# Cross-attention with a gated feed-forward on one core: two weight loads and four loads of normalised rows placed at other steps of the SyncE queue

## The chip, the cores and the metric

The kernel runs on one core of one Trainium2 chip. The metric is the device time of one execution in microseconds (us); lower is better. The time before is 431.15 us, the median of three executions.

## The reference

Eight batches of 128 rows of 512 numbers are normalised and attend to a context of the same shape, in 16 heads that are each split into four groups (m) of 8 columns with a softmax of their own. Then a feed-forward block with a hidden width of 1376 follows. Both parts are added to their inputs.

```python
def interfere(x):
    return x + 0.1 * amp[0] * jnp.einsum('bhsdi,hij->bhsdj', x, interference)
scores = jnp.einsum('bhqdm,bhkdm->bhqkm', qh, kh) / math.sqrt(dk)
weights = jax.nn.softmax(scores, axis=3)
out = jnp.einsum('bhqkm,bhkdm->bhqdm', weights, vh)
...
up = jnp.einsum('td,fd->tf', xf, W_up)
gate = jax.nn.silu(jnp.einsum('td,fd->tf', xf, W_gate))
y = jnp.einsum('tf,df->td', gate * up, W_down)
...
x = x + attention(layernorm(x), ctx_4096)
x = x + feed_forward(layernorm(x))
```

## The kernel before

**Steps.** The program is a list of numbered steps. Every engine walks through the same list and does its own share of each step in order; semaphores tie the engines together. Steps 0 to 63 are the attention: step g computes the scores of one pair of heads (batch g // 8) for their maxima (L952 on TensorE, reduced by VectorE at L759), and in the same loop the transposed scores of the pair of five steps earlier (L961), which ScalarE turns into exponentials (L590). TensorE may start step g only when VectorE has reduced the scores of step g - 1 and ScalarE has taken the exponentials of step g - 1, because the banks are used again. After the scores come the products of probabilities and values (L984), in six of every eight steps, and then the jobs that `plan()` placed at the step: projections (L887, `projection`), transposes, and parts of the feed-forward.

**Splits.** Products in float32 are made from a high and a low part. ScalarE copies the high part, VectorE subtracts it to get the low part. For the weights of feed-forward block j these are the jobs `("ffw", j, k)`: ScalarE at L568 (gH, uH, dH), VectorE at L720 (gL, uL, dL). `SPLITS` gives their steps: block 0 at 53, 55 and 56, block 1 at 57, 58 and 59. Both engines work in strict order: ScalarE waits at a split until all three transfers of its block are in, and VectorE waits at its own half until ScalarE's is done.

```python
def split_weights_high(j, k):
    ...
    act.wait_ge(ffw_in[j % 2], 48 * (j // 2 + 1))
    act.activation((gH, uH, dH)[k][j][0:rows, 0:cols], fin[j % 2][k][0:rows, 0:cols], ACT.Copy
```

**SyncE.** Nearly all large transfers are issued by SyncE, in the order of the steps, and inside a step in the order of `WITHIN`; `ffw_load` and `x2_load` aren't in that list and so stand last in their step, `x2_load` ahead of `ffw_load`. Nothing ties SyncE to the steps but the waits of its transfers. Per batch it writes the stacked projections of K and Q to `stack_scratch` (L442: two transfers of kqH, one of kqL), waits until they have landed, and reads them back as one transfer of 1024 KB (L454, `Kst` or `Qst`). For the last batch, 7, these are the stack of Q at step 45 with its load at 47, and the stack of K at step 49 with its load at 51; both are first used at step 56.

```python
if j[0] == "stack_load":
    ...
    sp.wait_ge(stack_written[w], 16 * PARTS * (b + 1))
    ...
    sp.dma_start(st[:, :, :, :].rearrange("p u m t -> p (u m t)").bitcast(F32),
```

`load_weights(j)` (L412, L414) brings the three weight pieces of block j, 256 KB each, into one of two sets of buffers `fin`. For blocks 0 and 1 it has no wait that can hold it at these steps. `load_x2(b)` (L420) brings the normalised rows of batch b, high and low part, 256 KB each, back from scratch, after they were written there (L470; batches 0, 1, 2 and 3 at steps 24, 32, 40 and 48). All four batches of the first half are first used with gH and gL of block 0 by the first half of `gate` 0, at step 55 (L887, x2H and gH). SyncE also loads the rows x again (L463, `xres`) and writes x1 (L466, for batch 4 at step 51).

**GpSimd's queue.** After every second step a small job "shift" transposes the maxima; ScalarE copies them (L555, `nmT`) and GpSimd issues two transfers of 8 KB each (L546, `Qst<-nmT`) that put them into the rows of Q used by the second product. The shift of batch 6, part 0 is placed at step 50 and its result is needed by TensorE at step 53; part 1 is placed at step 52 and needed at step 55.

Of the kernel before, what the change touches and what calls it, by code (L numbers as in the profile page):

```python
# [65 lines left out]

UP = ((59, 60), (63, 64), (68,), (71,), (74,))

LOADS = (49, 52, 57, 60, 67, 69, 73)

SPLITS = ((53, 55, 56), (57, 58, 59), (60, 65, 66), (66, 67, 68), (70, 71, 72), (75, 75, 75), (76, 76, 76))

X2_LOADS = (45, 45, 45, 50)


def slot(b):
# [14 lines left out]
def plan():  # L91
# [3 lines left out]
    def place(step, *job):  # L95
        at.setdefault(max(step, FIRST), []).append(job)
# [15 lines left out]
    for b in range(B):  # L112
# [18 lines left out]
        for name in ("xres", "oT", "half_out", "out", "resid", "x1", "stats2", "norm2", "x2T", "x2"):  # L131
            if b < B - 1:
                place(t + RESULTS[name], name, b)
            elif name != "half_out":
                place(t + LAST[name], name, b)
    for b, g in enumerate(X2_LOADS):
        place(g, "x2_load", b)
    for j, g in enumerate(LOADS):
        place(g, "ffw_load", j)
# [990 lines left out]
```

## Time and profile before

| | |
|---|---|
| three executions | 430.1, 431.15 and 431.75 us |
| profiled execution, its own time | 432.98 us |
| its span, first to last instruction | 431.2 us |
| time outside the span | 1.78 us |
| TensorE busy | 408.7 us of the span (95%) |
| VectorE, ScalarE, GpSimd busy | 259.9, 170.3 and 57.0 us |
| mean granted clock of TensorE | 0.995 |

Times in the profile are counted from the first instruction of the span. PE is TensorE's matmuls, PEld its weight loads, DVE VectorE, ACT ScalarE, POOL GpSimd, SPq the queue of SyncE. An engine's idle time is put down to what released it. Steps have no marks in the profile; step 53 begins with the scores (L952) that start at 203.33 us, step 54 at 207.57 us and step 55 at 210.39 us, as the jobs behind them show (the projections of V of batch 7 in steps 53 and 54).

### The profile page before, as it was taken

To read this page: it belongs to the slowest core of one execution; us is meant where nothing else is said; L and a number is where in the kernel's file an instruction comes from. 1 tells how busy PE (TensorE), PEld (TensorE's weight loads), DVE (VectorE), ACT (ScalarE), POOL (GpSimd) and SP (SyncE) were. 2 spreads that over 40 slices of the span, in tenths; PEclk is the share of its full clock that TensorE was granted. 3 is DMA by queue.
4 is the path that set the end of the run, shared out by engine and by line. 5 is a ranking of instruction groups with operands and counts; after the bars stand their busy time and mean duration, and the time that the engine had idled before them with its cause. 6 is when DMAs were issued, how large, how long until landed. Compare 5 with 4: busy or idle time off the path is not lost. (4 is left out here: it accounts for less than half of the span.)

```text
span 431.2 us, 9142 instructions
## 1 busy us (share of the span) xinstructions
PE 408.7 (95%) x3614; PEld 319.4 (74%) x3614; DVE 259.9 (60%) x515; ACT 170.3 (39%) x374; POOL 57.0 (13%) x97
## 2 busy tenths in 40 slices
PE   7978999999999999997998999999999999999996
PEld 7965676777777777675766778688878888888875
DVE  2753887888988888878788566744522224222212
ACT  1533246555655555464565654333311111111110
POOL 2402322221221231222122100000000000000000
PEclk9999999999999999999899999999999999999999
DMA  8976775766686576499543143494030005000002
GB/s 210 351 208 232 220 249 176 227 197 204 220 247 196 141 238 233 144 342 305 180 135 87 68 113 133 150 340 127 1 98 0 0 2 192 5 0 0 2 0 97
DMA packets 64370, 65.44 MB, mean 152 GB/s; under 512 B 7000, under 2 KB 50008, under 8 KB 62264
## 3 DMA queue, kind: packets, MB, share of 16 engines
q1 hardware_dynamic: 61176, 64.30, 46.5%
q0 software_dynamic: 2048, 0.54, 0.6%
q8 instruction: 29, 0.48, 0.5%
q10 hardware_dynamic: 1104, 0.02, 0.1%
q14 instruction: 13, 0.11, 0.1%
HBM read 43.20 MB, written 22.02 MB: 151 GB/s over the span
## 5 line engine op out<-in xcount | busy, mean ns | idle before, releaser
L590 ACT ACTIVATE PT<-PS 128x512 f32<-128x512 f32 x128 | 69.5, 595 | 72.5 <-PE PS L961 70.6
L759 DVE TENSOR_REDUCE mx<-PS 128x4 f32<-128x512 f32 x128 | 82.1, 683 | 22.7 <-PE PS L952 22.4
L546 POOL DMA_DIRECT2D Qst<-nmT x64 | 36.9, 580 | 154.0 <-ACT nmT L555 153.8
L952 PEld LDWEIGHTS PS<-Kst,Qst 24*128 24x128 f32 x512 | 33.6, 186 | 26.3 <-issue 21.3
L736 DVE SCALAR_TENSOR_TENSOR cin<-xin,PS 128x512 f32<-128x512 f32 (+1 forms) x22 | 15.1, 687 | 58.9 <-ACT xin L575 58.8
L952 PE MATMUL PS<-Kst,Qst 24*128 24x128 f32 x512 | 42.5, 284 | 2.9 <-DMA Qst<-nmT 1.6
L961 PE MATMUL PS<-Qst,Kst 26*128 26x128 f32 x512 | 42.5, 284 | 0.0
L575 ACT ACTIVATE xin<-PS 128x512 f32<-128x512 f32 (+1 forms) x22 | 13.2, 598 | 65.9 <-PE PS L887 63.9
L984 PE MATMUL PS<-PT,Vpad 128*32 128x128 f32 x1024 | 37.9, 277 | 0.4 <-ACT reg L597 0.4
L887 PE MATMUL PS<-x2H,gH 128*128 128x512 f32 (+1 forms) x88 | 35.1, 399 | 1.4 <-DVE kq L744 1.1
L961 PEld LDWEIGHTS PS<-Qst,Kst 26*128 26x128 f32 x512 | 33.5, 186 | 1.8 <-issue 1.8
L887 PE MATMUL PS<-x2H,uH 128*128 128x512 f32 (+1 forms) x88 | 34.9, 396 | 0.0
L887 PE MATMUL PS<-x2H,gL 128*128 128x512 f32 (+1 forms) x88 | 34.4, 391 | 0.0
L887 PE MATMUL PS<-x2H,uL 128*128 128x512 f32 (+1 forms) x88 | 34.4, 390 | 0.0
L887 PE MATMUL PS<-x2L,gH 128*128 128x512 f32 (+1 forms) x88 | 34.4, 390 | 0.0
L887 PE MATMUL PS<-x2L,uH 128*128 128x512 f32 (+1 forms) x88 | 34.3, 390 | 0.0
L744 DVE SCALAR_TENSOR_TENSOR kq<-cin,PS 128x512 f32<-128x512 f32 (+1 forms) x22 | 15.1, 686 | 25.6 <-PE PS L887 25.2
L887 PE MATMUL PS<-WH,cH 128*128 128x512 f32 x64 | 28.1, 438 | 1.2 <-DVE cL L715 1.2
L984 PEld LDWEIGHTS PS<-PT,Vpad 128*32 128x32 f32 x1024 | 25.0, 109 | 4.3 <-ACT reg L597 0.7
L887 PE MATMUL PS<-WH,cL 128*128 128x512 f32 x64 | 25.7, 402 | 0.0
L887 PE MATMUL PS<-WL,cH 128*128 128x512 f32 x64 | 25.6, 400 | 0.0
L887 PEld LDWEIGHTS PS<-x2H,gH 128*128 128x128 f32 (+1 forms) x88 | 16.3, 185 | 5.9 <-DVE kq L744 1.4
(125 smaller groups left out, 783.7 us busy)
## 6 DMA issues: line engine op xcount, KB each, us to landing
stack_scratch<-kqH SPq DMA_DIRECT2D x32, 256.0 KB, 2.9
Kst<-stack_scratch SPq DMA_DIRECT2D x8, 1024.0 KB, 5.5
Qst<-stack_scratch SPq DMA_DIRECT2D x8, 1024.0 KB, 5.0
stack_scratch<-kqL SPq DMA_DIRECT2D x16, 256.0 KB, 3.2
fin<-in_WgT_dram SPq DMA_DIRECT2D x10, 256.0 KB, 3.2
fin<-in_WuT_dram SPq DMA_DIRECT2D x10, 256.0 KB, 4.2
fin<-in_WdT_dram SPq DMA_DIRECT2D x10, 256.0 KB, 4.5
xin<-in_x_dram SPq DMA_DIRECT2D x8, 256.0 KB, 6.0
```

The costliest lines, as they stand in the source:

```text
L546: pool.dma_start(Qst[slot(j[1])][RROWS + p:P:SLOT, u, :, :].bitcast(F32), nmT[q % 2][4 * M * p:4 * M * (p + 1), :].bitcast(F32)).then_inc( ...
L575: act.activation(th[0:mj, :], PS[0:mj, GUBANK[n][0], :], ACT.Tanh, scale=0.5).then_inc(th_ready, 1)
L590: act.activation(PT[e % PTN][:, k, :, :], PS[:, 2 + k, :].rearrange("p (c t) -> p c t", c=4), ACT.Exp, scale=DK ** -0.5).then_inc(exp_read ...
L736: dve.scalar_tensor_tensor(out=hu[0:mj, :], in0=th[0:mj, :], scalar=1.0, in1=PS[0:mj, GUBANK[n][0], :], op0=ALU.add, op1=ALU.mult).then_in ...
L744: dve.scalar_tensor_tensor(out=hf[0:mj, :], in0=hu[0:mj, :], scalar=0.5, in1=PS[0:mj, GUBANK[n][1], :], op0=ALU.mult, op1=ALU.mult).then_i ...
L759: dve.tensor_reduce(mx[:, 2 * i + k, :], PS[:, k, :].rearrange("p (m t) -> p m t", m=M), AX.X, ALU.max, negate=True).then_inc(max_ready, 1)
L887: last = pe.matmul(out_, lhs(l, i), rhs(r, i), start=(i == k == 0), stop=(i == n - 1 and k == 2))
L952: last = pe.matmul(PS[:, h, m * S:m * S + S], Q[SLOT * q:SLOT * q + RROWS, u, m, :], K[SLOT * q:SLOT * q + RROWS, u, m, :], start=True, st ...
L961: last = pe.matmul(PS[:, 2 + h, m * S:m * S + S], K[SLOT * q:SLOT * q + SROWS, u, m, :], Q[SLOT * q:SLOT * q + SROWS, u, m, :], start=True ...
L984: last = pe.matmul(PS[32 * m:32 * m + 32, 4, 0:S], Vpad[b % 2][:, h, m, :], PT[v % PTN][:, h % 2, m, :], start=(h % PER == 0), stop=(h == ...
```

## The change

Two tuples of step numbers change. The weights of blocks 0 and 1 are loaded at steps 51 and 54 and no longer at 49 and 52. The normalised rows of batches 0 to 3 are loaded at steps 45, 47, 48 and 53 and no longer at 45, 45, 45 and 50.

```diff
-LOADS = (49, 52, 57, 60, 67, 69, 73)
+LOADS = (51, 54, 57, 60, 67, 69, 73)
...
-X2_LOADS = (45, 45, 45, 50)
+X2_LOADS = (45, 47, 48, 53)
```

SyncE's order of issue around it, before: stack Q 7, rows 0, 1, 2, load Q 7, xres 4, write rows 3, stack K 7, weights 0, rows 3, load K 7, x1 4, weights 1. After: stack Q 7, rows 0, load Q 7, xres 4, rows 1, write rows 3, rows 2, stack K 7, load K 7, x1 4, weights 0, rows 3, weights 1. The same transfers are made with the same sizes. No wait is added or taken away in the program text; the splits, the matmuls and all buffers stay where they are.

## Rows read from the trace of the kernel before

**Rows 1.** The page: span, TensorE's busy time, the chain by engine.

```profile
span 431.2 us, 9142 instructions
...
PE 408.7 (95%) x3614; PEld 319.4 (74%) x3614; DVE 259.9 (60%) x515; ACT 170.3 (39%) x374; POOL 57.0 (13%) x97
...
PE 35%; DVE 1%; issue 0%
```

**Rows 2.** Who waited for whom, TensorE: total us, times, longest us.

```profile
PE PS L952 <- DMA Qst<-nmT: 1.6, 1, 1.6
```

**Rows 3.** Windows: us, busy us of each engine, granted clock, DMA share, GB/s.

```profile
200.00:204.00 4.00, 1.99 (x41) 1.64 (x45) 3.48 (x10) 1.52 (x5) 1.31 (x3) 1.00 1.10 340
204.00:208.00 4.00, 4.00 (x38) 2.77 (x42) 2.54 (x6) 1.77 (x4) 0.39 (x1) 0.60 1.01 347
```

**Rows 4.** TensorE in order of time, 203 to 211 us: start, us, instruction, idle before.

```profile
203.33 0.33 PE L952 MATMUL PS<-Kst,Qst 24*128 24x128 f32 x2 [1.59 <-DMA Qst<-nmT]
...
204.72 0.78 PE L887 MATMUL PS<-WH,cH 128*128 128x512 f32 x1
...
207.57 0.47 PE L952 MATMUL PS<-Kst,Qst 24*128 24x128 f32 x2
...
208.84 0.48 PE L887 MATMUL PS<-WH,cH 128*128 128x512 f32 x1
...
210.39 0.33 PE L952 MATMUL PS<-Kst,Qst 24*128 24x128 f32 x2
```

**Rows 5.** VectorE in order of time, steps 52 to 54.

```profile
201.12 1.29 DVE L759 TENSOR_REDUCE mx<-PS 128x4 f32<-128x512 f32 x2 [0.34 <-PE PS L952]
...
204.31 1.28 DVE L759 TENSOR_REDUCE mx<-PS 128x4 f32<-128x512 f32 x2
...
205.92 0.68 DVE L720 TENSOR_TENSOR gL<-fin,gH 128x512 fp32r<-128x512 f32 x1
208.55 1.29 DVE L759 TENSOR_REDUCE mx<-PS 128x4 f32<-128x512 f32 x2 [1.95 <-PE PS L952]
```

**Rows 6.** ScalarE in order of time, steps 53 and 54.

```profile
204.07 1.08 ACT L590 ACTIVATE PT<-PS 128x512 f32<-128x512 f32 x2 [1.69 <-PE PS L961]
...
205.20 0.64 ACT L568 ACTIVATE gH<-fin 128x512 fp32r<-128x512 f32 x1
208.59 1.09 ACT L590 ACTIVATE PT<-PS 128x512 f32<-128x512 f32 x2 [2.75 <-PE PS L961]
```

**Rows 7.** SyncE's queue in order of time, 195 to 205 us.

```profile
195.74 0.56 SPq L442 DMA_DIRECT2D stack_scratch<-kqL  x1
196.34 0.75 SPq L412 DMA_DIRECT2D fin<-in_WgT_dram  x1
...
199.75 0.41 SPq L454 DMA_DIRECT2D Kst<-stack_scratch  x1
...
202.56 2.32 SPq L414 DMA_DIRECT2D fin<-in_WdT_dram  x1
```

**Rows 8.** The page's DMA issues, all of the run: count, KB each, median us to landing.

```profile
Kst<-stack_scratch SPq DMA_DIRECT2D x8, 1024.0 KB, 5.5
...
stack_scratch<-kqL SPq DMA_DIRECT2D x16, 256.0 KB, 3.2
```

**Rows 9.** DMA issues of single short windows, at 195.7, 198.2, 199.7 and 202.6 us.

```profile
stack_scratch<-kqL SPq DMA_DIRECT2D x1, 256.0 KB, 4.0
...
fin<-in_WdT_dram SPq DMA_DIRECT2D x1, 256.0 KB, 5.7
Qst<-nmT POOLq DMA_DIRECT2D x2, 8.0 KB, 4.3
...
Kst<-stack_scratch SPq DMA_DIRECT2D x1, 1024.0 KB, 8.2
...
fin<-in_WdT_dram SPq DMA_DIRECT2D x1, 256.0 KB, 8.2
Qst<-nmT POOLq DMA_DIRECT2D x2, 8.0 KB, 5.2
```

## The prediction

> **What bounds the kernel now.** I read the page first: TensorE is busy 95% of the span and almost the whole chain that ended last is its own work [rows 1]. So a moved transfer can only gain where TensorE waits for one, or lose where it makes a new wait. The list of waits gives one such place in the whole run: once, for 1.6 us, TensorE waited for the small transfer `Qst<-nmT` [rows 2]. TensorE's own order of time puts it at the start of step 53, where the engine was idle from 201.74 to 203.33 us [rows 4]. The windows around it show what else happens: the DMA engines are fully busy from 200 to 208 us at about 340 GB/s, and the granted clock is 0.60 in the four microseconds after the wait [rows 3]; the matmuls of the projection that starts at 204.72 run at the lower of the two levels, 1.2 GHz. Then I read VectorE and ScalarE in the same steps [rows 5, 6], to see what would hold TensorE next, and SyncE's queue with the landing times [rows 7, 8, 9], which is where the change is made.
>
> **What the moved loads do to the DMA engines.** The transfers around steps 45 to 54 are the same, so nothing is saved in bytes, and each still costs SyncE its 0.4 to 0.8 us of issuing, more where the rings are full (2.32) [rows 7]. Only the order changes. Now the weights of block 0 (three transfers) and the rows of batch 3 (two) are issued from 196.34 us on, while SyncE would otherwise wait for the stack of K to land: kqL, issued at 195.74, takes 4.0 us and the load of K goes out at 199.75 [rows 7, 9]. The 1.25 MB in between therefore cost SyncE nothing, but they fill the rings in which the two `Qst<-nmT` transfers of step 50 travel; these take 4.3 us on average, where part 1's (5.2 us, step 52) isn't needed before step 55 [rows 9].
>
> *Part 1, the wait at step 53 goes.* After the change the rings hold only the K stack's writes when the small transfers are issued. They should take clearly less than 4.3 us and be in before 202.4. What is late next is VectorE: its maxima of step 52 start at 201.12 and take 1.29 us [rows 5], so with about 0.04 us of release step 53 can begin at 202.45 in place of 203.33. That is 0.88 us. An idle stretch of 0.7 us is left, and I expect no fall of the clock behind it. The projection before step 54 then takes as long as the one that starts at 208.84 and ends at step 55, 1.55 us, in place of 204.72 to 207.57, 2.85 us: 1.30 us saved. From 202.45 TensorE would reach step 54 at 202.45 + (204.72 - 203.33) + 1.55 = 205.39; VectorE's maxima of step 53, which VectorE reaches only after other work at 204.31, end at 205.59 [rows 5], so step 54 begins at 205.63. Step 54 itself took 2.82 us with the first scores still at the low clock; six small matmul pairs less slow give about 0.28 back, so 2.54. Step 55 could begin at 205.63 + 2.54 = 208.17, against 210.39 before: **-2.2 us**, if nothing new is late.
>
> *Part 2, block 0's weights come late.* They now stand behind the load of K and the write of x1. ScalarE wants them as much earlier as the step begins earlier, at 205.20 - 0.88 = 204.3 [rows 6]. Their landing is worked out so: kqL issued at 195.74, plus 3.2, the median of its sixteen [rows 8], since no weights crowd it (4.0 before [rows 9]): K load at 198.95. K's landing, median 5.5 [rows 8]: 204.45. Behind K the rings deliver in order: before, K landed at 199.75 + 8.2 = 207.95 and the last piece of the next block at 202.56 + 8.2 = 210.76 [rows 7, 9], so x1 and three weight pieces (1.05 MB) took 2.81 us, or 373 GB/s. The same four transfers stand behind K again: 204.45 + 2.8 = **207.25 us**.
>
> ScalarE sits at gH until then, with the exponentials of step 54 queued behind it; VectorE sits at gL, with the maxima of step 54 queued behind that. TensorE waits for both before step 55. From landing: gH 0.64 [rows 6], gL 0.68, maxima 1.29 [rows 5] and about 0.1 of release, 2.7 us. Step 55 begins at 207.25 + 2.7 = 209.95. The exponentials alone would be done near 209.0 (gH, then 1.09), so VectorE decides. Against 210.39 that leaves **-0.44 us** of the 2.2.
>
> *Part 3, the clock.* TensorE would have done step 54 at 208.17 and idle until 209.95: 1.8 us, where 1.59 us was followed by a fall [rows 4]. I expect the fall again, now behind step 55, and take for it what one projection lost, **+1.30 us** (the half of `gate` 0 in step 55 has the same six matmuls). Its bounds: zero, if the fall doesn't come, and 1.6, with the 0.28 of scores beside it.
>
> *Part 4, the rest.* The rows of batch 3 now land behind block 0, 0.5 MB at 373 GB/s, 1.4 us: 208.7, and their first use lies behind the scores and value products of step 55, 1.39 us in step 53 [rows 4], at 211.3 or, with part 1's gain whole, at 209.5: hidden by the wait for block 0 itself. Block 1 lands about 2.1 us later still, near 211; its first split is at step 57, two steps of 2.8 to 4.2 us [rows 4] behind the start of 55, which hide it. The small transfers of step 52 travel in full rings as before, 5.2 us from 202.7 and 203.2, done by 208.4, under the new start of 55. Spreading rows 0 to 2 over steps 45 to 48 lets the load of Q go out earlier, and Q isn't used before step 56; the traffic of 183 to 195 us stays the same total, and the writes of K's stack could be later by what the rings run dry, under 1 us, which is the other end of kqL's 3.2 (4.0: +0.8).
>
> **Sum.** -0.88 (wait), -1.30 (slow projection), +0.24 (VectorE holds step 54 from 205.39 to 205.63), -0.28 (slow scores), +1.78 (new wait ahead of step 55, 208.17 to 209.95), +1.30 (the clock falls behind it) = +0.86 us. In the profiled execution's own time that is 432.98 + 0.86 = 433.8; the three executions shown have a median of 431.15, which gives **432.0 us**. Whether a given one of them had the fall of the clock can't be seen; their spread of 1.65 us is the size of one.
>
> **Rivals.**
> - *A wait moves from step 53 to step 55, clock falls* (the forecast): 432.0, from 431.2 to 433.0 with K's load 0.8 us earlier or later. Chance 0.48.
> - *The same, and the clock doesn't fall*: -0.44, 430.7. For it: one idle stretch of 1.8 us is hardly longer than the 1.59, and there TensorE had been busy for only 1.99 of four microseconds [rows 3], where after the change the steps around the pause are full. 0.24.
> - *The weights land in time*, by 205.5: the whole -2.2, 428.95. It needs K and what is behind it faster by 1.7 us. Against it: the load of K has a median of 5.5 [rows 8]. For it: the last piece is issued near 202.0 (K's issue at 198.95, then x1, which waits for VectorE's sum near 199.2, and two pieces of 0.75 us or more [rows 7]), and 256 KB in quiet rings take 3.2 [rows 8], which is 205.2. The Trainium skill (DMA: Bandwidth & Descriptors, "Anatomy of one DMA — SWDGE (gpsimd) path") fits a transfer as about 2.0 us plus its bytes at 436 GB/s, a fit for the GpSimd path. By it the K load, x1 and block 0, 2.1 MB, would take 6.8 us from 198.95, an estimate of 205.8, and step 55 would begin at 208.5, a gain of 1.9 us; the row's 373 GB/s and 5.5 us speak against. Chance 0.16.
> - *Slower, by a late last weight piece*: it is issued near 202.0, behind K, x1 and two others; if it takes the 8.2 us that block 1's took [rows 9], it lands at 210.2, step 55 begins at 212.9, +2.5, and the fall adds 1.3: 435.0. From a landing of 208.6 on (step 55 at 211.3, +0.9, with the fall +2.2) the kernel is slower by over 0.5%. Against it: then the rings held 1.25 MB of other loads ahead. 0.12.
>
> **How the numbers follow.** About 0.5%, 2.15 us, is what a measurement of this kernel can tell from no change: 429.0 to 433.3. The first two cases lie inside it but for the upper edge of the first; the third lies across its lower end, half of it outside; the last is outside. Faster 0.09, same 0.76, slower 0.15. The range takes in the clean gain's edge and half the way to the late piece: 429.2 to 433.7.
>
> **What would show it.** In the changed kernel's trace: TensorE's wait for `Qst<-nmT` gone, step 53 beginning 0.9 us earlier with full clock in the V projections; the load of K issued near 199 and landing near 204.5; ScalarE idle ahead of gH until about 207.2, released by `fin`; VectorE idle ahead of gL; TensorE idle for nearly 2 us ahead of step 55, and a granted clock of 0.5 shortly after. The prediction is wrong if block 0 lands before 205.5 (then a clean gain), if the small transfers are still late at step 53, or if a wait appears that isn't named here, such as in the steps 48 to 51.

## The result, and the profile after

The changed kernel takes 436.32 us (four executions, 435.74 to 437.78) against 431.45 us before (four, 430.1 to 431.94): ratio 1.0115, 95% interval 1.0087 to 1.0143. It is slower by 1.1%, 4.9 us. The forecast was 432.0 with a range from 429.2 to 433.7. The profiled execution took 436.33 us with a span of 434.5.

The page of the changed kernel: the same work in a longer span; the chain is still TensorE's, and the clock line has a second dip, near the start, beside the one in mid-span [rows 1].

```profile
span 434.5 us, 9142 instructions
...
PE 408.4 (94%) x3614; PEld 319.3 (73%) x3614; DVE 260.4 (60%) x515; ACT 170.3 (39%) x374; POOL 57.0 (13%) x97
...
PEclk9989999999999999999899999999999999999999
...
PE 35%; DVE 1%; issue 0%
```

Who waited for whom in the changed kernel, TensorE and ScalarE. The wait for the small transfers [rows 2] is gone; a wait for VectorE's maxima, longest 3.9 us, and one of ScalarE for the weights, 5.1 us, have come.

```profile
PE PS L952 <- DVE mx L759: 5.8, 4, 3.9
```

```profile
ACT gH L568 <- DMA fin<-in_WdT_dram: 5.1, 1, 5.1
```

Windows of the changed kernel, as [rows 3]. From 200 to 204 us the DMA engines are less busy (0.61, before 1.10), then full for eight microseconds; TensorE does nearly nothing from 208 to 212, and behind that its clock is 0.57.

```profile
200.00:204.00 4.00, 2.91 (x62) 2.33 (x63) 3.49 (x10) 2.31 (x7) 1.36 (x3) 1.00 0.61 148
204.00:208.00 4.00, 3.89 (x37) 2.60 (x36) 1.88 (x5) 0.42 (x2) 0.34 (x1) 1.00 1.05 345
208.00:212.00 4.00, 0.22 (x1) 0.00 (x0) 1.78 (x3) 2.45 (x8) 0.26 (x1) 1.00 1.11 341
212.00:216.00 4.00, 3.84 (x47) 3.27 (x48) 3.06 (x10) 1.48 (x5) 0.93 (x2) 0.57 0.36 97
```

TensorE in order of time in the changed kernel, the starts of steps 53, 54, 55 and 56 and what is between, as [rows 4]. Step 53 begins 0.92 us earlier, step 54 2 us earlier, step 55 1.8 us later, step 56 3.3 us later.

```profile
202.41 0.33 PE L952 MATMUL PS<-Kst,Qst 24*128 24x128 f32 x2 [0.73 <-DVE mx L759]
...
205.59 0.33 PE L952 MATMUL PS<-Kst,Qst 24*128 24x128 f32 x2
...
212.16 0.33 PE L952 MATMUL PS<-Kst,Qst 24*128 24x128 f32 x2 [3.94 <-DVE mx L759]
...
212.90 1.51 PE L984 MATMUL PS<-PT,Vpad 128*32 128x128 f32 x24
...
217.30 0.33 PE L952 MATMUL PS<-Kst,Qst 24*128 24x128 f32 x2
```

ScalarE and VectorE of the changed kernel, as [rows 6] and [rows 5]: both stand in front of block 0's first split, and the exponentials and the maxima of step 54 come behind it.

```profile
204.13 0.28 ACT L597 ACTIVATE reg<-PS 128x128 f32<-128x128 f32 x1
209.55 0.63 ACT L568 ACTIVATE gH<-fin 128x512 fp32r<-128x512 f32 x1 [5.14 <-DMA fin<-in_WdT_dram]
210.09 1.07 ACT L590 ACTIVATE PT<-PS 128x512 f32<-128x512 f32 x2
```

```profile
205.78 0.17 DVE L769 TENSOR_TENSOR nm<-mx,nm 128x16 fp32r<-128x16 f32 x1
210.22 0.69 DVE L720 TENSOR_TENSOR gL<-fin,gH 128x512 fp32r<-128x512 f32 x1 [4.26 <-ACT gH L568]
210.82 1.28 DVE L759 TENSOR_REDUCE mx<-PS 128x4 f32<-128x512 f32 x2
```

SyncE's queue in the changed kernel, as [rows 7], and the landing times of short windows at 195.7, 197.7 to 198.3, 200.5 and 203.2 us, as [rows 9]. SyncE stands still from 196.2 to 200.5 us, until kqL has landed; the last piece of block 0 lands at 203.21 + 6.3 = 209.5.

```profile
195.68 0.51 SPq L442 DMA_DIRECT2D stack_scratch<-kqL  x1
200.51 0.33 SPq L454 DMA_DIRECT2D Kst<-stack_scratch  x1
...
201.37 0.43 SPq L412 DMA_DIRECT2D fin<-in_WgT_dram  x1
201.84 1.33 SPq L412 DMA_DIRECT2D fin<-in_WuT_dram  x1
203.21 0.96 SPq L414 DMA_DIRECT2D fin<-in_WdT_dram  x1
```

```profile
stack_scratch<-kqL SPq DMA_DIRECT2D x1, 256.0 KB, 4.8
...
Qst<-nmT POOLq DMA_DIRECT2D x2, 8.0 KB, 2.8
...
Kst<-stack_scratch SPq DMA_DIRECT2D x1, 1024.0 KB, 5.5
...
fin<-in_WdT_dram SPq DMA_DIRECT2D x1, 256.0 KB, 6.3
```

**Where 4.9 us come from.** The profiled executions differ by 3.3 us in the span, and all of it arises between steps 52 and 56: from the start of step 52 to that of step 56 it is 13.56 us before (200.41 to 213.97) and 16.93 us after (200.37 to 217.30). The rest of the 4.9 comes from the profiled execution of the kernel before, which is longer than its median. It had both a slow start (last section) and a fall of the clock at step 53, each worth about 1.6 us; its span was 431.2, and a median of 431.45 stands for a span of about 429.7. About half of the kernel's executions have no fall at all, as the runs below show.

### The profile page after: what moved, and what is told of

It reads as the page before. It is cut to its first block and busy times, and to the rows that moved or that the text cites. A ratio compares the mean times of both kernels' runs of the same rounds, so it can differ in the third digit from the quotient of the medians.

```text
span 434.5 us, 9142 instructions
## 1 busy us (share of the span) xinstructions
PE 408.4 (94%) x3614; PEld 319.3 (73%) x3614; DVE 260.4 (60%) x515; ACT 170.3 (39%) x374; POOL 57.0 (13%) x97
```

## The experiments

Each was timed in five rounds beside the kernel before on the same chip, with six to twelve executions each. The table gives the times, and the lengths of steps 52 to 55, from one start of TensorE's score matmuls to the next, so that what happens elsewhere in an execution doesn't blur the stretch. The lengths come from one profiled execution of each kernel, the medians from all.

| kernel | median us | ratio, 95% interval | 52 to 53 | 53 to 54 | 54 to 55 | 55 to 56 | sum |
|---|---|---|---|---|---|---|---|
| before, as profiled | 431.45 | | 2.92 | 4.24 | 2.82 | 3.58 | 13.56 |
| changed | 436.32 | 1.0115 (1.0087, 1.0143) | 2.04 | 3.18 | 6.57 | 5.14 | 16.93 |
| block 0 moved alone | 436.29 | 1.0109 (1.0079, 1.0139) | 2.05 | 3.18 | 6.47 | 6.46 | 18.16 |
| rows moved alone | 432.52 | 1.0031 (1.0012, 1.0050) | 2.05 | 3.17 | 3.19 | 5.08 | 13.49 |
| block 0 moved back | 431.51 | 1.0000 (0.9978, 1.0021) | 2.79 | 2.96 | 2.56 | 3.59 | 11.90 |
| first split at step 54 | 431.23 | 0.9993 (0.9971, 1.0015) | 2.04 | 3.17 | 2.81 | 3.82 | 11.84 |
| wait for the gate piece alone | 433.52 | 1.0043 (1.0022, 1.0064) | 2.04 | 3.18 | 5.55 | 5.18 | 15.95 |
| block 0 behind rows 3 | 437.02 | 1.0126 (1.0089, 1.0164) | 2.05 | 3.18 | 7.60 | 5.87 | 18.70 |
| rows 0 to 2 early | 434.05 | 1.0067 (1.0040, 1.0094) | 2.05 | 3.17 | 5.87 | 5.15 | 16.24 |
| both cures | 430.73 | 0.9998 (0.9973, 1.0024) | 2.04 | 3.18 | 3.56 | 6.50 | 15.28 |
| gate piece first | 430.00 | 0.9971 (0.9944, 0.9998) | 2.47 | 2.97 | 2.71 | 3.59 | 11.74 |
| gate piece first, again | 429.82 | 0.9984 (0.9964, 1.0004) | 2.05 | 3.18 | 3.20 | 3.59 | 12.02 |

### Which part of the change: block 0 alone

```diff
-LOADS = (49, 52, 57, 60, 67, 69, 73)
+LOADS = (51, 52, 57, 60, 67, 69, 73)
```

> Weights of block 0 at step 51 in place of 49, all else as before (weights of block 1 at 52, rows at 45, 45, 45, 50). Theory A, that the loss comes from block 0 landing late behind the load of K and holding ScalarE and VectorE in step 53: K issued near 199.8 with the rows of batch 3 ahead of it, block 0 landing near 209.3, step 55 beginning near 212, TensorE idle for over 3 us ahead of it and the clock falling behind: 435 to 437 us. Rival B, that the moved rows are what costs (they delay kqL by 0.8 us and stand behind block 0): this kernel stays at 431 to 433.

436.29 us: the whole loss with one number changed. TensorE stands for 3.85 us ahead of step 55 and ScalarE for 5.05 us ahead of gH. Behind that TensorE is busy without a pause, but nearly the whole of step 55 runs at the lower clock (granted 0.50 from 212 to 216 us), and the step takes 6.46 us, where the changed kernel's took 5.14.

```profile
208.35 0.63 ACT L568 ACTIVATE gH<-fin 128x512 fp32r<-128x512 f32 x1 [5.05 <-DMA fin<-in_WdT_dram]
```

```profile
201.30 0.33 PE L952 MATMUL PS<-Kst,Qst 24*128 24x128 f32 x2 [0.72 <-DVE mx L759]
...
210.95 0.47 PE L952 MATMUL PS<-Kst,Qst 24*128 24x128 f32 x2 [3.85 <-DVE mx L759]
```

Theory A holds, and rival B falls as the main cause.

### Which part: the rows alone

```diff
-X2_LOADS = (45, 45, 45, 50)
+X2_LOADS = (45, 47, 48, 53)
```

> Only the rows moved to steps 45, 47, 48 and 53, weights at 49 and 52 as before. Theory A: block 0 is issued at 196.3 and lands near 204, under the splits of step 53, so no wait there: 429.5 to 432.5 us, with TensorE's wait for the small transfer of step 50 smaller or the same. Rival B: 434 us or more. The rows of batch 3 stand behind block 1 here and land near 211, which may hold the first half of gate 0 by up to 1 us.

432.52 us, slower by 0.3%, at the upper edge of what was expected. There is no wait at gH. TensorE's wait for the small transfers of step 50 is gone too, although block 0 stands where it stood before: they took 3.6 us. Two other waits came: the rows of batch 3, now behind block 1, land at 204.86 + 6.5 = 211.4, and the first half of gate 0 begins at 211.44 with TensorE idle for 1.26 us; and the small transfers of step 52, which travel in full rings (5.4 us), hold step 55 for 0.56 us. The profile puts these two idle times down to ScalarE and to issue; the landings fit them to 0.1 us. And kqL, with block 0 issued right behind it in still full rings, took 6.4 us.

```profile
201.56 0.33 PE L952 MATMUL PS<-Kst,Qst 24*128 24x128 f32 x2 [0.72 <-DVE mx L759]
...
207.92 0.32 PE L952 MATMUL PS<-Kst,Qst 24*128 24x128 f32 x2 [0.56 <-issue]
...
211.44 0.47 PE L887 MATMUL PS<-x2H,gH 128*128 128x512 f32 x1 [1.26 <-ACT x2H L555]
```

### Block 0 back at its old step

```diff
-LOADS = (51, 54, 57, 60, 67, 69, 73)
+LOADS = (49, 54, 57, 60, 67, 69, 73)
```

(against the changed kernel)

> The changed kernel with only the weights of block 0 back at step 49 (block 1 at 54, rows at 45, 47, 48, 53). Theory A: the whole loss of the changed kernel goes: 429 to 432 us; the order between the two stacks is then kqL, block 0, load K, x1, rows 3, block 1. Rival B: it keeps 2 us or more of the loss, 433.5 to 436.

431.51 us, ratio 1.0000: the loss is gone. TensorE's wait for the small transfers of step 50 is back (they took 4.2 us), though the rows of batch 3 no longer travel with them. But SyncE's queue up to the load of K is the same here as with the rows moved alone, where they took 3.6 us and held nothing. Block 0 lengthens them, against 2.8 us in the changed kernel; whether TensorE then waits differs between two traces of the same order. This time the clock didn't fall behind it, and the step took 2.96 us, not 4.24:

```profile
201.83 0.33 PE L952 MATMUL PS<-Kst,Qst 24*128 24x128 f32 x2 [1.47 <-DMA Qst<-nmT]
```

### The split one step later

```diff
-SPLITS = ((53, 55, 56), (57, 58, 59),
+SPLITS = ((54, 55, 56), (57, 58, 59),
```

(against the changed kernel)

> The changed kernel with the first split of block 0 at step 54 in place of 53. Theory A says that what hurts is the place where the two engines stop: now the exponentials and maxima of step 54 go ahead of it, step 55 begins near 208.2, and the wait for 209.5 falls before step 56's work, with 2.8 us of cover gained. gL is ready near 211, the first half of gate 0 begins near then: step 56 near 213, 431 to 433.5 us. Rival C, that TensorE waits for the transfers anyway because gate 0 needs them at step 55: 435 us or more, no better than the changed kernel.

431.23 us. Nothing was moved in SyncE's queue, the weights land as late as before (gH begins at 209.29), and the whole loss is gone. So this lateness costs nothing by itself; what costs is which work stands behind the split in the two engines' order. ScalarE's wait is 1.44 us in place of 5.14, and TensorE's is 0.17.

```profile
209.29 0.63 ACT L568 ACTIVATE gH<-fin 128x512 fp32r<-128x512 f32 x1 [1.44 <-DMA fin<-in_WdT_dram]
```

```profile
208.53 0.33 PE L952 MATMUL PS<-Kst,Qst 24*128 24x128 f32 x2 [0.17 <-issue]
```

Rival C falls.

### Is the landing passed on one for one

Two kernels move only the landing that ScalarE waits for. The first, against the changed kernel, makes the first split wait for the gate piece alone, whose transfer now signals a semaphore of its own, `gate_in`:

```diff
-                act.wait_ge(ffw_in[j % 2], 48 * (j // 2 + 1))
+                if (j, k) == (0, 0):
+                    act.wait_ge(gate_in, 16)
+                else:
+                    act.wait_ge(ffw_in[j % 2], 48 * (j // 2 + 1) - 16 * (j % 2 == 0))
```

> The changed kernel, but the first split of block 0 waits only for the gate piece, the first of the three transfers, on a semaphore of its own. In the changed kernel that piece landed at 201.37 + 6.2 = 207.6, the last at 209.5. Theory A, the landing that ScalarE waits for sets step 55 one for one: TensorE's idle time ahead of step 55 falls from 3.9 to about 2.0 us and the time by 1.9: about 434.4 us. Rival D, that VectorE's own work or the clock holds step 55: under 0.5 us gained.

433.52 us, 2.8 us under the changed kernel, more than forecast. In its trace step 54 to 55 takes 5.55 us, 1.02 us less: there K's load went out at 199.16 and the gate piece landed at 200.01 + 6.6 = 206.6, 1.4 us ahead of the last one (201.71 + 6.3 = 208.0), not 1.9. The other 1.9 us by which this profiled execution is shorter in its span lie ahead of step 52, which starts at 198.51 and not at 200.37; the edit doesn't touch that part.

```profile
206.68 0.63 ACT L573 ACTIVATE gH<-fin 128x512 fp32r<-128x512 f32 x1 [4.12 <-DMA fin<-in_WgT_dram]
```

The second, also against the changed kernel, puts block 0 behind the rows of batch 3:

```diff
-LOADS = (51, 54, 57, 60, 67, 69, 73)
+LOADS = (53, 54, 57, 60, 67, 69, 73)
```

> The changed kernel with block 0 at step 53, which puts it behind the two transfers of the rows of batch 3 and changes nothing else in SyncE's order. Theory A: the landing moves by these 0.5 MB, 1.4 us at the 373 GB/s of the forecast, and with it step 55 and the end: 437.7 us, ScalarE's idle time ahead of gH 6.5 us in place of 5.1. Rival: no further loss, if the rings catch up.

437.02 us. The last piece landed at 203.71 + 6.8 = 210.5, 1.0 us later than in the changed kernel, and step 55 began at 213.24, 1.08 us later: one for one within 0.1 us, in one profiled execution of each. The forecast of 1.4 us for the landing was too high, and so was its 437.7: the medians differ by 0.7 us.

```profile
213.24 0.47 PE L952 MATMUL PS<-Kst,Qst 24*128 24x128 f32 x2 [4.96 <-DVE mx L759]
```

### Why kqL landed late

```diff
-X2_LOADS = (45, 47, 48, 53)
+X2_LOADS = (45, 45, 45, 53)
```

(against the changed kernel)

> The changed kernel with the rows of batches 0 to 2 back at step 45 (rows 3 at 53, weights at 51 and 54). It asks why the writes of K's stack took 4.8 us and not the 3.2 that the forecast put in. Theory A1, the rings were still full because the rows of batches 1 and 2 and Q's load had been moved into the time before them: kqL lands 0.8 us sooner or more, step 55 comes by as much earlier, 435 to 435.8 us. Rival A2, the backlog is the same whatever the spread: 436 us or more, kqL 4.6 to 4.8.

434.05 us, below even what A1 gave. Step 54 to 55 took 5.87 us, 0.7 less than in the changed kernel; most of the rest, 1.7 us, lies ahead of step 52 in the profiled execution. kqL took 4.3 us in place of 4.8. By itself that 0.5 proves nothing: five kernels, the changed one among them, have the same order up to the load of K, with nothing behind kqL, and there it took 4.5, 4.5, 4.8, 5.3 and 5.7 us.

```profile
stack_scratch<-kqL SPq DMA_DIRECT2D x1, 256.0 KB, 4.3
```

```profile
stack_scratch<-kqL SPq DMA_DIRECT2D x1, 256.0 KB, 4.5
```

(the first with the rows early, the second with block 0 behind rows 3, whose rows are spread as in the changed kernel)

All twelve traces together point the way of A1. With rows 0 to 2 at step 45 (three kernels) kqL took 4.0, 4.3 and 4.6 us, with the rows spread 4.4 to 6.4. In the microsecond ahead of kqL's issue the DMA share was 0.61 before, 0.91 here and 1.07 in the changed kernel, which fits: the spread rows keep the DMA engines fuller when the writes begin. That isn't the whole of it: in the changed kernel the share is 0.40 and then 0.03 in the last two microseconds, 198.68 to 200.68, in which kqL landed. Why a transfer takes so long with nearly idle DMA engines stays open.

### Tries for a faster kernel

One issues only the gate piece at step 49, the other two pieces of block 0 at step 51 (with the semaphore of above, against the changed kernel):

```diff
+    place(49, "gate_load", 0)
...
+                    if j[0] == "gate_load":
+                        multiplied(sp, "proj", KW, B - 1)
+                        load_weights(0, (0,))
```

> A try for a faster kernel: of block 0 only the gate piece is issued at step 49, between kqL and the load of K, and waited for on a semaphore of its own; its other two pieces stay at step 51, rows at 45, 47, 48 and 53, block 1 at 54. Theory A: no wait at gH (the piece lands by 202), the small transfers of step 50 have only 256 KB more in their rings and TensorE's wait ahead of step 53 is 0.7 to 1.0 us: no fall of the clock in this stretch, 430 to 431 us, 0.1 to 0.3% below the kernel before. Rival: what the wait gave, VectorE takes back in steps 54 to 56, no difference.

430.00 us, ratio 0.9971. TensorE's wait for the small transfers is 1.16 us, which is more than expected; no split waits.

```profile
201.19 0.33 PE L966 MATMUL PS<-Kst,Qst 24*128 24x128 f32 x2 [1.16 <-DMA Qst<-nmT]
```

The other has both cures, at the changed kernel's steps: the gate piece alone, by the edit above, and the split moved:

```diff
-SPLITS = ((53, 55, 56), (57, 58, 59),
+SPLITS = ((54, 55, 56), (57, 58, 59),
```

> The changed kernel with both cures: the first split of block 0 waits for the gate piece alone, and it is placed at step 54. The piece lands about 2 us ahead of the last one, near 207.6, and ScalarE reaches the split near 207.8. Theory A: no wait for weights and none for the small transfers, so step 53 begins 2.05 us behind step 52 and no idle stretch over 1 us is left between steps 49 and 56: clock 1.000 in most executions, 429.5 to 430.5 us, under the kernel before by 0.3%. Rival: gL one step later holds the first half of gate 0, step 55 takes longer, no difference from the kernel before.

430.73 us, ratio 0.9998: no gain. Step 53 begins early as expected, and two later waits take it back, those that the kernel with the rows moved alone has: 0.92 us ahead of step 55, where the small transfers of step 52 took 5.8 us, and 2.10 us ahead of gate 0, where the last of the rows of batch 3 landed at 204.35 + 7.7 = 212.05. In the profiled execution the clock fell right behind. That execution is the slowest of the twelve, 434.13 us, so its waits aren't typical in size.

```profile
207.74 0.33 PE L957 MATMUL PS<-Kst,Qst 24*128 24x128 f32 x2 [0.92 <-issue]
...
212.10 0.47 PE L892 MATMUL PS<-x2H,gH 128*128 128x512 f32 x1 [2.10 <-issue]
```

Beside it the gate-first kernel once more, with no further edit:

> The kernel with the gate piece at step 49 once more, beside the former on one chip: 429.5 to 430.5 us if its gain was real (the ratio was 0.9971, interval 0.9944 to 0.9998), the same as before if it was drawn from the clock's falls.

429.82 us, ratio 0.9984 (0.9964 to 1.0004). This time TensorE's wait for the small transfers of step 50 is gone, and there is one of 0.58 us ahead of step 55. The twelve executions all have a mean clock of 1.000; of the first twelve, nine have (the others 0.988 to 0.996). Of 77 executions of the kernel before, taken beside these experiments, 39 have one above 0.998. With the two ratios it is likely faster than the kernel before by 0.2 to 0.3%, but the second interval takes in no change, so a gain isn't proved. In profiled executions without a fall the stretch takes 11.74 or 12.02 us, against 11.90 in the kernel with block 0 back, which has nearly the wait of before (1.47 us). So what gain there is should lie in falls that don't come; that is argued, not shown.

## Why the prediction was wrong, step by step

Two steps failed. The larger is the term +1.78 of the sum, TensorE's new wait ahead of step 55: it measured 3.94 us, because block 0 landed at 209.5 and not at 207.25. The other is the gain of 1.58 us that the sum took from a fall of the clock, which about half of the executions before don't have.

*Part 1, the wait at step 53.* Right: the small transfers took 2.8 us in place of 4.3, step 53 began at 202.41 (forecast 202.45), step 54 at 205.59 (205.63), held by VectorE's maxima as forecast. The Trainium skill (DMA: Bandwidth & Descriptors, "Issuing engines are not separate DMA queues") says that transfers of SyncE, ScalarE and GpSimd run on the same engines and interleave; the trace agrees, as GpSimd's 8 KB take 2.8 us where SyncE issues nothing beside them (changed kernel, step 50) and 4.3 to 5.2 where it does (before, steps 50 and 52).

*Part 1, what the gain counts against.* This step failed. The sum took 1.30 and 0.28 us for the fall of the clock out of the profiled execution and set the result against the median of all, although the text says itself that a given execution's fall can't be seen. Half of the executions of the kernel before don't have a fall. Block 0 moved back shows the same stretch with the wait (1.47 us) and without the fall: 11.90 us, 1.66 under the profiled 13.56. What that fall gave wasn't there to be gained in about half of the executions. Put right by itself, this makes the forecast 432.8 (half of it booked) to 433.6 (none), still inside the range.

*Part 2, the landing of block 0.* The mechanism was right to the row: ScalarE and VectorE stop in front of the split, the maxima behind it decide, step 55 begins 2.65 us behind the landing (forecast 2.7). The size was off, and this step failed: landing forecast at 207.25, measured 209.5. Of these 2.25 us, 1.6 are K's load going out at 200.51 and not at 198.95: kqL took 4.8 us where I put in the median of sixteen, 3.2, although the trace had 4.0 for this very transfer. "No weights crowd it" was the wrong reason: it took longer with no weights behind it than the 4.0 us with them, and what the runs point to is ahead of it, the spread rows. The forecast had seen this end (4.0: +0.8) and bounded it too low; 4.8 is +1.6. K's own 5.5 us was exact. The last 0.7 are x1 and block 0, which took 3.5 us behind K and not 2.8. Why isn't shown. The 2.8 was measured with no further load of SyncE behind the three pieces before 210.32 us; here the rows of batch 3 and block 1 were issued from 204.22 us on, and may have taken a share. (The 1.25 MB for five pieces in the prediction are 1.31 MB in the measure of its 1.05 MB for four; nothing hangs on it.) K, x1 and block 0 together took 209.5 - 200.51 = 9.0 us, so the rival in which the weights land in time is out. The fit of the Trainium skill (DMA: Bandwidth & Descriptors, "Anatomy of one DMA — SWDGE (gpsimd) path") gave 6.8 us for them, taken as one transfer, as an estimate; the trace doesn't agree, and the measurement decides.

*Part 3, the clock.* Right in kind, and near in size: behind an idle stretch of 3.94 us the clock fell, and step 56 began 3.33 us late where step 55 was 1.77 late, so the fall cost 1.56, forecast 1.30. It isn't a fixed price: step 55 took 3.59 us at full clock, 5.14 to 5.18 in three kernels with a wait of 2.9 to 3.9 us ahead of it, but 5.87 with block 0 behind rows 3 and 6.46 with block 0 moved alone. The bound of 1.6 was too low for these two, which lost 2.3 and 2.9 us.

*Part 4.* Right for the changed kernel, where nothing waited for rows 3 or block 1. But its cover was the wait for block 0 itself. Where that wait was cured, the rows of batch 3 and the small transfers of step 52 were next, 2.10 and 0.92 us in the slowest execution with both cures, 1.26 and 0.56 with the rows moved alone.

*The sum.* In the profiled executions: +0.86 forecast, +2.21 for step 55 later than forecast, +0.26 for the fall, which is the 3.3 us measured. Against the medians it is 1.5 more, by which the profiled execution of before (432.98) stands above its median, while that of the changed kernel is at its median: 4.9. Whether a middling execution of before lacks the fall or the slow start can't be told from its time, as both are worth about 1.6 us. The rival "a late last weight piece" had the place and the direction, 435.0, at 0.12, and its landing of 210.2 is nearer to the measured 209.5 than the forecast's 207.25. Part of that is luck: it had the last piece issued near 202.0 and under way for 8.2 us, and it was issued at 203.2 and took 6.3.

## What to carry to other kernels

Of a load that is moved behind another in one queue, take each wait of the chain from the row of that very transfer in the same traffic, not from a median over quiet times, and give it a wide bound: with one and the same order of issue it took 4.5 to 5.7 us here. Before moving it, look at what stands behind its first consumer in strict order on that engine: one step later for the consumer was worth all of the 4.9 us that the load's lateness cost. And look whether the profiled execution has a fall of the clock that others lack, before its cost is booked as a gain.

## What the runs showed of the hardware

*The same kernel differs by steps of 1.6 us.* Spans of the kernel before with a mean clock of 1.000 lie in two groups, 427.6 to 428.6 and 429.4 to 430.3 us. One such step is at the very start. The first 32 projection matmuls, before and after:

```profile
6.88 5.39 PE L1018 MATMUL PS<-BD,Wn 128*128 128x128 f32 x32 [1.21 <-DVE BD L707]
```

```profile
6.69 3.81 PE L1018 MATMUL PS<-BD,Wn 128*128 128x128 f32 x32 [1.61 <-DVE BD L707]
```

The same instructions took 1.58 us more in one execution, although the granted clock is 1.00 in both from 6 to 12 us. In the profiled execution of the changed kernel this was made up for by a fall near 30 us, the early dip of its clock line, so that both kernels stood at the same time at step 52.

*An idle stretch of 1.5 us may or may not be followed by a fall.* 1.59 us was (before), 1.47 us wasn't (block 0 moved back); each of the five traces with 2.9 to 5.0 us ahead of step 55 has a fall behind it. At step 53 the fall cost about 1.6 us. So for an idle stretch of about 1.5 us the fall is a chance, and its cost belongs into a sum only with that chance.

*The order of issue alone doesn't tell when a transfer lands.* kqL of batch 7 took 4.5 to 5.7 us with nothing issued behind it and the same order ahead of it; with block 0 issued right behind, it took 4.0 (before), 5.2 (block 0 moved back) and 6.4 us (rows moved alone). Whether what is issued behind it slows it isn't shown.
